# A cross-attention and mixture-of-experts block: the attention's output projection as three products of rounded high and low parts

## What was changed

The output projection takes `aoT` and `wo` apart into a rounded high part and the rest. ScalarE writes `woh` once before the loop, VectorE writes `wol` once at the end of its step 0. In each step ScalarE writes `aoTh`, and VectorE then writes `aoTl` at the end of its step, behind the second softmax shift. TensorE does six `float32r` products in place of two in `float32`, and waits for `aoTl`, where it waited for `aoT`.

```diff
-        aoT = place("aoT", [P, NB, S])
+        aoTh = place("aoTh", [P, NB, S], F32R)
+        aoTl = place("aoTl", [P, NB, S], F32R)
...
+        woh = place("woh", [P, NB, D], F32R)
+        wol = place("wol", [P, NB, D], F32R)
...
             hsT_to_sbuf(0)
+            act.wait_ge(y_done, B)
+            act.wait_ge(attw_loaded, N_ATTW * 16)
+            act.activation(woh[:, :, :], wo[:, :, :], ACT.Copy).then_inc(woh_done, 1)
...
                 if do.prev:
                     act.wait_ge(aoT_ps, t)
-                    act.activation(aoT[:, :, :], aoT_bank.rearrange("p (g s) -> p g s", g=NB), ACT.Copy) \
-                        .then_inc(aoT_sb, 1)
+                    act.activation(aoTh[:, :, :], aoT_bank.rearrange("p (g s) -> p g s", g=NB), ACT.Copy) \
+                        .then_inc(aoTh_done, 1)
...
                     if do.route:
-                        pe.wait_ge(aoT_sb, t - 1)
+                        pe.wait_ge(aoTl_done, t - 1)
                     mix(t - 1, 1 - p, 0)
...
-                    pe.wait_ge(aoT_sb, t)
+                    if isinstance(t, int) and t == 1:
+                        pe.wait_ge(wol_done, 1)
+                    pe.wait_ge(aoTl_done, t)
                     if do.cur:
                         pe.wait_ge(att_exp, 2 * t + 1)
                     for g in range(NB):
-                        m = nc.tensor.matmul(bank[0][0:S, :], aoT[:, g, :], wo[:, g, :], start=(g == 0),
+                        nc.tensor.matmul(bank[0][0:S, :], aoTl[:, g, :], woh[:, g, :], start=(g == 0), stop=False)
+                        nc.tensor.matmul(bank[0][0:S, :], aoTh[:, g, :], wol[:, g, :], start=False, stop=False)
+                        m = nc.tensor.matmul(bank[0][0:S, :], aoTh[:, g, :], woh[:, g, :], start=False,
                                              stop=(g == NB - 1))
                     m.then_inc(mla_ps, 1)
...
                 if do.cur:
                     softmax_shift(t, 1)
+                if isinstance(t, int) and t == 0:
+                    dve.wait_ge(woh_done, 1)
+                    dve.tensor_tensor(wol[:, :, :], wo[:, :, :], woh[:, :, :].bitcast(F32), ALU.subtract) \
+                        .then_inc(wol_done, 1)
+                if do.prev:
+                    dve.wait_ge(aoTh_done, t)
+                    dve.tensor_tensor(aoTl[:, :, :], aoT_bank.rearrange("p (g s) -> p g s", g=NB),
+                                      aoTh[:, :, :].bitcast(F32), ALU.subtract).then_inc(aoTl_done, 1)
```

More of the change, by code:

```diff
@@ L390, in build @@
         aoT_ps = sem("aoT_ps")
-        aoT_sb = sem("aoT_sb")
+        aoTh_done = sem("aoTh_done")
+        aoTl_done = sem("aoTl_done")
+        woh_done = sem("woh_done")
+        wol_done = sem("wol_done")
         mla_ps = sem("mla_ps")
```

## The program it belongs to

```python
scores = jnp.einsum('bhsk,bhtk->bhst', Q[..., :KPH], K) / math.sqrt(KPH)
attn = jax.nn.softmax(scores, axis=-1)
ao = jnp.einsum('bhst,bhtv->bhsv', attn, V)
ao = ao.transpose(0, 2, 1, 3).reshape(B, S, H * KPH)           # 100 x 256 for each sequence
ao = jnp.concatenate([ao, jnp.zeros((B, S, D - LAT), ao.dtype)], axis=-1)
mla_out = ao @ o_w + o_b                                       # the output projection
probs = jax.nn.softmax(mla_out @ router_w + router_b, axis=-1)
topw, topi = jax.lax.top_k(probs, TOPK)
```

## The kernel as it stood

| what | value |
|---|---|
| time, median of 3 runs | 1198.41 us (1194.61 to 1200.72) |
| profiled execution, its own time | 1193.44 us |
| its span in the profile | 1191.8 us |
| mean granted TensorE clock | 0.973 of full speed |
| TensorE matmul busy | 1096.9 us (92%) |
| VectorE busy | 852.4 us (72%) |
| ScalarE busy | 580.6 us (49%) |

### Profiler output for the unedited kernel

The page is one execution under the profiler, slowest core; times in us unless marked ns, Lnnn a source line. Parts: engine busy times, 40 slices in busy tenths (PEclk is TensorE's granted clock), DMA queues, the critical chain, the costliest instruction groups (busy, mean ns, idle before and its releaser), DMA issues.

```text
span 1191.8 us, 21195 instructions
## 1 busy us (share of the span) xinstructions
PE 1096.9 (92%) x6788; PEld 901.8 (76%) x6788; DVE 852.4 (72%) x1986; ACT 580.6 (49%) x1292; POOL 267.7 (22%) x222
## 2 busy tenths in 40 slices
PE   3999999968999989999999929999999999999997
PEld 3666666646666668877788718998999999899986
DVE  3765555538999966666676538888888888878874
ACT  1344444345666624444443415565556466555642
POOL 1033000015666611222222220111111111121111
PEclk9999999998999999999999959999999999999999
DMA  7344332349990000100112347657867785877660
GB/s 198 112 131 139 106 99 99 122 84 342 381 372 10 0 13 15 29 23 19 28 28 65 102 150 265 216 189 254 252 209 238 232 263 176 261 237 233 212 214 1
DMA packets 123840, 182.32 MB, mean 153 GB/s; under 512 B 36904, under 2 KB 38156, under 8 KB 123800
## 3 DMA queue, kind: packets, MB, share of 16 engines
q1 hardware_dynamic: 112894, 165.73, 41.2%
q0 software_dynamic: 10496, 15.27, 6.5%
q10 hardware_dynamic: 410, 0.82, 0.2%
HBM read 133.74 MB, written 51.95 MB: 156 GB/s over the span
## 4 chain that ended last, share of the span: by engine, by line
PE 68%; DVE 12%; ACT 6%; DMA 5%; issue 5%; SPq 2%; POOL 1%; DVEq 1%; ACTq 0%; POOLq 0%
PE bank L1018 7%; PE bank L1211 7%; PE bank L1213 6%; PE bank L1212 6%; PE bank L1227 6%; PE bank L1229 6%; PE bank L1228 6%; DMA ctx<-in_ctx_dram 5%; PE bank L1103 4%; DVE Wel L1415 3%; PE bank L1177 3%; PE bank L1071 2%; PE bank L1080 2%; ACT att L850 2%; PE bank L1119 2%
## 5 line engine op out<-in xcount | busy, mean ns | idle before, releaser
L1211 PE MATMUL bank<-mTh,w1l 128*128 128x256 f32 x640 | 181.9, 284 | 4.7 <-DVE w1l L1614 4.7
L1213 PE MATMUL bank<-mTh,w1h 128*128 128x256 f32 x640 | 181.8, 284 | 0.0
L1212 PE MATMUL bank<-mTl,w1h 128*128 128x256 f32 x640 | 181.8, 284 | 0.0
L722 POOL DMA_INDIRECT out_dram<-y_t,row_i x40 | 70.5, 1763 | 415.6 <-DVE y_t L1638 336.8
L920 ACT ACTIVATE w2h<-raw 128x512 fp32r<-128x512 f32 x160 | 99.6, 623 | 110.1 <-PE bank L1229 108.3
L695 POOL TENSOR_TENSOR We<-We,W_hc 128x512 f32<-128x512 f32 x64 | 100.1, 1595 | 211.8 <-ACT We L810 211.8
L1211 PEld LDWEIGHTS bank<-mTh,w1l 128*128 128x128 f32 x640 | 123.5, 193 | 5.8 <-issue 5.1
L1227 PE MATMUL bank<-w2h,h1l 128*128 128x512 f32 x320 | 126.4, 395 | 0.0
L1229 PE MATMUL bank<-w2h,h1h 128*128 128x512 f32 x320 | 124.8, 390 | 0.0
L1228 PE MATMUL bank<-w2l,h1h 128*128 128x512 f32 x320 | 124.6, 390 | 0.0
L1212 PEld LDWEIGHTS bank<-mTl,w1h 128*128 128x128 f32 x640 | 123.5, 193 | 0.7
(11 more groups left out here) (206 smaller groups left out, 2377.3 us busy)
## 6 DMA issues: line engine op xcount, KB each, us to landing
raw<-in_L_ffn_w_dram SPq DMA_DIRECT2D x40, 1024.0 KB, 7.1
raw<-in_L_ffn_w_dram SPq DMA_DIRECT2D x20, 2048.0 KB, 9.3
lists<-zeros SPq DMA_DIRECT2D x12, 2560.0 KB, 21.1
ctx<-in_ctx_dram SPq DMA_DIRECT2D x16, 768.0 KB
xs<-lists SPq DMA_DIRECT2D x20, 512.0 KB, 8.3
ctx<-in_ctx_dram SPq DMA_DIRECT2D x16, 512.0 KB
b_t<-in_L_ffn_b_dram SPq DMA_DIRECT2D x20, 256.0 KB, 5.8
out_dram<-x_all SPq DMA_DIRECT2D x1, 3200.0 KB
```

The source lines that it names most:

```text
L1211: nc.tensor.matmul(bank[f % 2][:, 0:TR], wl, mTh[p][:, c, :], start=(c == 0), stop=False)
L1212: nc.tensor.matmul(bank[f % 2][:, 0:TR], wh, mTl[p][:, c, :], start=False, stop=False)
L1213: m = nc.tensor.matmul(bank[f % 2][:, 0:TR], wh, mTh[p][:, c, :], start=False, stop=(c == KC - 1))
```

## A guess before measuring

TensorE was taken to bound the attention loop; 0.42 us saved a step against a start about 0.5 us later gave about +0.1, 16 x 0.1 = 1.6 us, so 1199.5 us, likely between 1193 and 1205.

## Measured

New time over old: 1.0026, so close to no change.

The changed kernel takes 1199.3 us (median of 22 runs, 1197.23 to 1201.56), the kernel before 1195.72 us (22 runs, 1192.81 to 1200.72): ratio 1.0026, 95% interval 1.0016 to 1.0037. That is slower by about 3.1 us (1.9 to 4.4), within half a per cent.

A forecast was written before the change was run, and what follows sets the result against it.

The forecast's parts named there:

- TensorE bounds the loop, and the two full products hold 1.80 us of a step: Attention loop, sixteen steps of about 16.1 us: TensorE is the bound, two output-projection products take 1.80 us of a step.
- Six rounded products at 0.23 us, 1.38 us, save 0.42 us a step: Output projection on TensorE: six rounded products, 1.38 us, replace 1.80 us; alone 0.42 us a step, 6.7 us saved.
- The low part is late because VectorE's queue has the second softmax shift in front of it: VectorE, each step: the shift ends at 577.24, then the subtraction, estimated at 0.38 us, ends near 577.63.
- The late start costs about 0.5 us: TensorE, each step: after hand-over and unhidden weight load (0.14 to 0.17), the first product starts about 0.5 us later.
- The sum of +0.1 us a step: Attention loop: 0.42 us saved against about 0.5 us later start, about +0.1 us a step, 16 x 0.1 = 1.6 us.
- The splitting of the weights costs nothing: At the loop's start, once, on ScalarE and VectorE: splitting the weights was taken to cost nothing.

## Review

### Why the prediction was right

The prediction was that time would hardly move, at 1199.5 us, because a saving in TensorE's products and a later start of them would nearly cancel. Measured were 1199.3 us against 1195.72, +3.1 us or 0.26% (1.9 to 4.4 us). The main cause is what was forecast: three rounded products for one do save TensorE time, but the low part reaches TensorE late, and the loop's step grows from 16.13 to 16.23 us. With the steps at the loop's ends, which lose more, this is 2.5 us of the 3.1. Part of the agreement in the absolute time is luck: the prediction started from 1198.41 us, the median of three runs, and the 22 runs have 1195.72. As a difference 1.6 us was forecast by the sum of the steps and 1.1 by the two times, and about twice that was measured.

Point by point:

- TensorE bounds the loop, and the two full products hold 1.80 us of a step: right. With the wait for the low part taken away (the subtraction left out of each step, the six products kept) the kernel took 1192.5 us, ratio 0.9968 (0.9953 to 0.9983), its step 15.80 us.
- Six rounded products at 0.23 us, 1.38 us, save 0.42 us a step: the direction was right, the term too large. Without the wait they take 1.47 us, because the first product behind the rank products takes 0.31 us; the saving is 0.33 us a step.
- The low part is late because VectorE's queue has the second softmax shift in front of it: right. In the trace of the changed kernel the shift ends at 582.77, the subtraction runs from 582.69 by the records to 583.04, and the first product starts at 583.10. With the subtraction moved ahead of the shift, and nothing else changed, the step fell from 16.23 to 16.01 us and the kernel took 1193.58 us, ratio 0.9993 (0.9977 to 1.0009).
- The late start costs about 0.5 us: it was 0.26 us of idle TensorE and 0.17 us by which the first product takes longer (0.48 us against 0.31), 0.43 together. With the late low part kept and the two full products put back the step was 16.56 us against 16.13, which is this cost measured by itself; that kernel took 1207.69 us, ratio 1.0099 (1.0079 to 1.012).
- The sum of +0.1 us a step: the saving and the cost were each forecast some 0.1 us too large. Their difference came out right, with luck in that the two errors cancel: +0.10 us in the middle of the loop and 0.138 us as the mean of 13 steps. Over the loop it is 2.5 us, as its ends lose more, where 1.6 was forecast.
- The splitting of the weights costs nothing: this is borne out for the work and not for the time. With the splitting alone added to the kernel before, the time was 1197.75 us, ratio 1.0017 (1.0004 to 1.0029), about 2 us. No step of the 13 got longer (209.23 us in both), and at the loop's start the splitting delays nothing (12.68 us from the first query and key products to the second, with and without it, in traces with an equal clock there). The 2 us come with a lower granted clock, 0.970 against 0.973 as the median of the runs: at 0.970 five runs with the splitting have a mean of 1197.33 us and three without it 1197.74, at 0.971 it is 1196.69 (three runs) against 1195.74 (three). In its trace TensorE ran at half its clock in a stretch of the cross-attention where it had the full clock before, and lost 2.9 us there, 170 us ahead of the first added instruction. Whether something of a longer program brings the lower clock on, or those runs had it by chance, was not settled. The change itself does not need this term, since the loop's 2.5 us lie inside the measured 1.9 to 4.4.

The changed kernel, profiled twice, showed 7.03 and 5.41 us for the same 32 matmuls at the loop's start, so the moment of the clock's change is not the program's alone. The Trainium skill, "TensorE: Matmul & The Clock Gate", Part 1 (The HAM clock gate), states that the gate's time base runs freely and does not start anew with a kernel. The traces agree, by these 7.03 and 5.41 us.

### What to carry to other kernels

Splitting a product into rounded parts saved 0.33 us a step here where TensorE had no low part to wait for, and lost 0.10 where the low part came late. Against the saving, count the extra hop to another engine, what stands ahead of the subtraction in that engine's queue, and the first weight load, which no earlier matmul hides once TensorE has waited. Here moving one subtraction ahead of a softmax reduction that could wait gave back 0.22 us a step, more than the whole change had cost in the loop, although the timed runs do not show that kernel to be faster than the kernel before (ratio 0.9993, 0.9977 to 1.0009). For differences of a few microseconds compare the steady steps of two traces (they repeated to 0.05 us over 13 steps here) and not the spans (8.1 us apart for 3.1 us), and read the granted clock of the timed runs beside their times.

### What the runs showed of the hardware

A stretch of TensorE work behind idle time ran at a granted clock of 0.50 (1.2 of 2.4 GHz), and how long it stayed there differed between executions of the same program: 32 matmuls took 7.03 us with the clock at 0.50 from 426 to 432 us, and 5.41 us in the second execution with a mean of 0.72 in that stretch. Four other matmuls took 3.62 us in one trace and 1.88 in another, at a mean granted clock of 0.52 to 0.62 and of 1.00. A rounded product of 100 rows and 512 columns takes 0.23 us at the full clock. The two 512-column products in full precision take 1.80 us when their weights are loaded under the matmuls before (in the kernel before), and 1.96 when TensorE has just waited (with these products put back and the late start kept).
